# Router keys from VectorE's products of raw tokens, with the third group routed earlier and W1 fetched by the sync engine

### Which function is being tuned?

```python
x = _layer_norm(src + attn, ln1_g, ln1_b)          # attn: 16 heads of 8, softmax, projected by Wo
keys = (x @ router_w + router_b)[..., 0]
expert_idx = jnp.remainder(jnp.floor(keys).astype(jnp.int32), N_EXPERTS)
for e in range(N_EXPERTS):
    h = jax.nn.relu(x @ W1[e] + b1[e])             # 128 -> 512
    y = h @ W2[e] + b2[e]
    ff_out = ff_out + jnp.where((expert_idx == e)[..., None], y, 0.0)
return _layer_norm(x + ff_out, ln2_g, ln2_b)
```

### What was edited?

The key is computed from r1, the tokens before their norm. With rstd and the scaled mean from GpSimd's coefficients, key = rstd * (r1 . (ln1_g * router_w)) less the mean's part, plus constants. ln1_g * router_w is made a diagonal by ACT in the layers, and PE's product of ones with it gives every partition a copy (`rw_bc`), together with the two sums that the constants need. DVE computes the products and their sums (`dot`), and `route` makes the key with three small instructions. `back_to_cols`, `xa_cols` and `router` go.

Order: for groups 0 and 1, `route` moves from t = 1 to t = 0, `ranks` and `places` from t = 2 to t = 1, `finish_first` from t = 0 to t = 1. Group 2's first norm, dot and route stand behind the loop, ahead of `attended(14)`; its ranks on PE stand ahead of `weighted(15)`, its places ahead of `attended(15)`. Group 3's route stands in round 1 of the experts, its places in round 2, its steering at the end of round 3. On GpSimd the counts of groups 0 and 3 and the scatter of group 0 come earlier.

SP fetches W1 in between its row loads, the first two of a phase ahead of the phase's wait for the scatter; each waits until its buffer is free (`hid_p`). In phases 0 and 1 ACT takes three relu chunks of four, DVE one. A diff of the core:

```diff
+        weighed = sb("weighed", [P, TPC, P])
+        dots = sb("dots", [P, TPC])
+        diag = sb("diag", [P, P + 2])
+        rw_bc = sb("rw_bc", [P, P + 2])
...
+        def act_chunks(i):
+            return 3 if i < first_slot[-2] else 2
+
         def hidden_half(i, c):
-            half, at = divmod(c, FC // 2)
+            half = c >= act_chunks(i)
+            at = c - act_chunks(i) * half
             return bank[2 * (i % 2) + half][:, at * P:(at + 1) * P]
...
-            for i in range(NS):
-                b = phase_of(i)
-                if i == first_slot[b]:
-                    sp.wait_ge(s["steer_r"], b + 1)
-                    for g in range(PHASES[b - 1][0] + 1 if b else 0, PHASES[b][0] + 1):
-                        sp.wait_ge(scattered[g], 16 * TPC)
+
+            def tile_rows(i):
                 row = sp.value_load(steer[0:1, 2, i:i + 1], min_val=0, max_val=ROWS - P)
                 sp.dma_start(sorted_tile(i), table.ap()[bass.ds(row, P), :]).then_inc(tile_in[i], 16)
+
+            def tile_w1(i):
+                at = sp.value_load(steer[0:1, 1, i:i + 1], min_val=0, max_val=(NE - 1) * P)
+                wait(sp, "hid_p", i - W1_BUFS + 1)
+                sp.dma_start(w1_of[:, i % W1_BUFS, :],
+                             w1.rearrange("e d f -> (e d) f")[bass.ds(at, P), :]).then_inc(w1_in[i % W1_BUFS], 16)
+
+            for b in range(len(PHASES)):
+                begin, end = first_slot[b], first_slot[b + 1]
+                sp.wait_ge(s["steer_r"], b + 1)
+                tile_w1(begin)
+                tile_w1(begin + 1)
+                for g in range(PHASES[b - 1][0] + 1 if b else 0, PHASES[b][0] + 1):
+                    sp.wait_ge(scattered[g], 16 * TPC)
+                for i in range(begin, begin + 3):
+                    tile_rows(i)
+                for i in range(begin + 2, end):
+                    tile_w1(i)
+                    if i + 1 < end:
+                        tile_rows(i + 1)
             sp.wait_ge(s["out_done"], 16 * NS)
...
+            pool.memset(ones_f[:, :], 1.0).then_inc(s["consts"], 1)
...
             own_queries(2)
             add_bias(3)
             residual(2)
+            running_counts(0)
             coefficients(3, 0)
             skip_rows(3)
-            running_counts(0)
+            scatter_rows(0)
             own_keys(3)
             coefficients(4, 1)
             own_queries(3)
-            scatter_rows(0)
             residual(3)
             running_counts(1)
             scatter_rows(1)
@@ -621,6 +644,7 @@
             running_counts(2)
             scatter_rows(2)
             coefficients(6, 1)
+            running_counts(NG - 1)
...
-                if p == 0:
-                    running_counts(NG - 1)
                 if p == 1:
                     scatter_rows(NG - 1, 2, 4)
...
-            def back_to_cols(g):
-                pe.wait_ge(s["xh1_r"], g + 1)
-                for t in range(TPC):
-                    last = turn(bank[5][:, t * P:(t + 1) * P], pay[:, TPC * g + t, 0:P])
-                last.then_inc(s["xh1T_p"], 1)
-
-            def router(g):
-                pe.wait_ge(s["xaT_s"], g + 1)
-                if g == 0:
-                    pe.wait_ge(s["rw_in"], 16)
-                for t in range(TPC):
-                    last = pe.matmul(bank[5][:, t:t + 1], xaT[:, t * P:(t + 1) * P], rw_s[:, :],
-                                     start=True, stop=True)
-                last.then_inc(s["key_p"], 1)
...
+                    pe.wait_ge(s["consts"], 1)
+                    pe.wait_ge(s["diag_r"], 1)
+                    pe.matmul(bank[4][:, P:2 * P + 2], ones_f[:, :], diag[:, :], start=True, stop=True).then_inc(s["bvo_p"], 1)
...
-                    router(g - 2)
+                    ranks(g - 2)
                 if t == 2 and 1 <= g < NG - 1:
                     turn_xn(g + 1)
-                if t == 2 and g >= 2:
-                    ranks(g - 2)
...
-                if t == 0 and g >= 2:
-                    back_to_cols(g - 2)
...
             weighted(NT - 2, 0)
-            back_to_cols(NG - 2)
             turn_tile(1)
             step(2 * NT + 2)
             weighted(NT - 2, 1)
             choose(0)
             hidden(0)
-            router(NG - 2)
+            ranks(NG - 2)
             weighted(NT - 1, 0)
             weighted(NT - 1, 1)
             for i in range(NS):
                 if i + 2 < NS:
                     turn_tile(i + 2)
-                if i == 0:
-                    ranks(NG - 2)
                 if i + 1 < NS:
                     choose(i + 1)
                     hidden(i + 1)
                 if i == 0:
                     project(NG - 1)
-                if i == 2:
-                    back_to_cols(NG - 1)
                 output(i)
                 if i == 2:
-                    router(NG - 1)
-                if i == 3:
                     ranks(NG - 1)
...
+                if j == 2:
+                    act.wait_ge(s["rw_in"], 16)
+                    act.activation(diag[:, P:P + 1], rw_s[:, :], ACT.Identity, scale=col(R_G1)).then_inc(s["prep_cols"], 1)
+                    act.activation(diag[:, P + 1:P + 2], rw_s[:, :], ACT.Identity, scale=col(R_B1LN))
+                    act.wait_ge(s["prep_cols"], 4)
+                    act.activation(diag[:, 0:P], ident[:, :], ACT.Identity, scale=diag[:, P:P + 1]).then_inc(s["diag_r"], 1)
...
-            def xa_cols(g):
-                act.wait_ge(s["xh1T_p"], g + 1)
-                act.activation(xaT[:, :], bank[5][:, :], ACT.Identity, scale=col(R_G1),
-                               bias=col(R_B1LN)).then_inc(s["xaT_s"], 1)
...
-            def fetch(i):
+            def choose(i):
 
                 if i in first_slot[:-1]:
                     act.wait_ge(s["steer_r"], phase_of(i) + 1)
-                at = chosen[i] = act.value_load(steer[0:1, 1, i:i + 1], min_val=0, max_val=(NE - 1) * P)
-                act.dma_start(w1_of[:, i % W1_BUFS, :],
-                              w1.rearrange("e d f -> (e d) f")[bass.ds(at, P), :]).then_inc(w1_in[i % W1_BUFS], 16)
...
-                for c in range(FC // 2):
+                for c in range(act_chunks(i)):
...
+            def dot(g):
+
+                wait(dve, "dots_r", 2 * g)
+                dve.tensor_tensor(weighed[:, :, :], r1[:, :, :], rw_bc[:, 0:P].unsqueeze(1).to_broadcast([P, TPC, P]),
+                                  ALU.mult).then_inc(s["dots_r"], 1)
+                dve.wait_ge(s["dots_r"], 2 * g + 1)
+                dve.tensor_reduce(dots[:, :], weighed[:, :, :], AX.X, ALU.add).then_inc(s["dots_r"], 1)
...
-                dve.wait_ge(s["key_p"], g + 1)
-                ch.then(dve.tensor_scalar(key[:, :], bank[5][:, 0:TPC], rb_bc[:, :], None, ALU.add))
+                dve.wait_ge(s["norm_co_r"], FIRST_NORM[g] + 1)
+                dve.wait_ge(s["dots_r"], 2 * g + 2)
+                ch.mark(dve.tensor_tensor(key[:, :], dots[:, :], norm_co[:, 1, 0, :], ALU.mult))
+                ch.then(dve.tensor_scalar(key0[:, :], norm_co[:, 1, 1, :], rw_bc[:, P:P + 1], rw_bc[:, P + 1:P + 2],
+                                          ALU.mult, ALU.subtract))
+                ch.then(dve.tensor_tensor(key[:, :], key[:, :], key0[:, :], ALU.subtract))
...
+            ch.then(dve.tensor_copy(rw_bc[:, :], bank[4][:, P:2 * P + 2]))
+            ch.then(dve.tensor_tensor(rw_bc[:, P + 1:P + 2], rw_bc[:, P + 1:P + 2], rb_bc[:, :], ALU.add))
...
                     attended(ch, n - 3)
-                if t == 0 and g >= 2:
+                if t == 1 and g >= 2:
                     finish_first(g - 2, first)
-                if t == 3 and g >= 1:
+                if t == 3 and 1 <= g < NG - 1:
                     first = first_norm(g - 1, FIRST_NORM[g - 1])
                 if n:
                     maxima(n, 1)
@@ -1556,13 +1561,20 @@
                 if n == 1:
                     front_rows(1)
                     SharedNorm(FRONT_NORM[1], 0, x1_tile)
+                if t == 3 and 1 <= g < NG - 1:
+                    dot(g - 1)
+                if t == 0 and g >= 2:
+                    route(ch, g - 2)
                 if t == 1 and g >= 2:
-                    route(ch, g - 2)
+                    places(ch, g - 2)
                 if t == 2 and g >= 2:
-                    routed(g - 2)
+                    steered(g - 2)
+            first = first_norm(NG - 2, FIRST_NORM[NG - 2])
             attended(ch, NT - 3)
+            dot(NG - 2)
+            route(ch, NG - 2)
+            attended(ch, NT - 2)
             finish_first(NG - 2, first)
-            attended(ch, NT - 2)
 
             chosen = {}
...
-                    route(ch, NG - 2)
+                    places(ch, NG - 2)
                     attended(ch, NT - 1)
+                    steered(NG - 2)
                 if i == 0:
-                    routed(NG - 2)
                     first = first_norm(NG - 1, FIRST_NORM[NG - 1])
+                    dot(NG - 1)
+                if i == 1:
```

(10 more changed lines are left out.)

28 lines of the change are left out of this document (10 added, 18 removed).

### What does the profiler show before the change?

How to read it: one execution, slowest core, us unless ns; L and a number is a source line. 1 busy time by engine, 2 the same in 40 slices (tenths; PEclk the granted TensorE clock), 3 DMA queues, 4 the chain that set the end, 5 groups by cost and what they waited for, 6 DMA issues and landing times.

```text
span 339.6 us, 7329 instructions
## 1 busy us (share of the span) xinstructions
PE 261.7 (77%) x2365; PEld 177.2 (52%) x2365; DVE 241.7 (71%) x668; ACT 187.2 (55%) x400; POOL 167.6 (49%) x362
## 2 busy tenths in 40 slices
PE   1576758768777684796999999999889697769960
PEld 1233535535545562263565556555545586669850
DVE  5997888888888887464476598577842577738781
ACT  2224689699797987436657557556434213314420
POOL 2314676576565745514552565375330072755765
PEclk9999779799797997579999999999976969959995
DMA  4899930000000000000000000001033135466400
GB/s 146 206 340 336 331 83 2 1 0 2 0 0 4 1 0 2 0 0 2 2 0 6 0 3 2 2 2 65 33 87 118 34 98 154 129 185 188 145 25 21
DMA packets 22012, 23.37 MB, mean 69 GB/s; under 512 B 1842, under 2 KB 18639, under 8 KB 21975
## 3 DMA queue, kind: packets, MB, share of 16 engines
q1 hardware_dynamic: 17862, 14.74, 15.0%
q10 hardware_dynamic: 2736, 4.98, 5.1%
q0 software_dynamic: 1376, 3.18, 2.6%
HBM read 10.80 MB, written 12.29 MB: 68 GB/s over the span
## 4 chain that ended last, share of the span: by engine, by line
PE 36%; DVE 32%; POOL 14%; issue 10%; ACT 2%; DMA 2%; DVEq 2%; POOLq 1%; SPq 0%; ACTq 0%
PE scores L804 8%; PE bank L853 7%; POOL ln_tmp L464 5%; DVE pair_st L1314 5%; DVE early L1308 4%; PE bank L661 3%; DVE mneg L1432 3%; PE scores L820 2%; DVE h_fwd L1579 2%; PE scores L687 2%; DVE early L353 2%; DVE early L1326 2%; PE scores L824 1%; PE bank L778 1%; POOL sorted_rows L571 1%
## 5 line engine op out<-in xcount | busy, mean ns | idle before, releaser
L1432 DVE TENSOR_REDUCE mneg<-scores 128x8 bf16<-128x1024 f32 x32 | 38.9, 1219 | 31.7 <-PE scores L804 31.7
L1155 ACT ACTIVATE probs<-scores 128x1024 f32<-128x1024 f32 x32 | 33.0, 1030 | 29.7 <-PE scores L824 29.5
L1308 DVE TENSOR_TENSOR_SCAN early<-a_both,bank 128x512 f32<-128x512 f32 x32 | 38.8, 1212 | 4.3 <-issue 3.9
L439 POOL TENSOR_SCALAR a_both<-early 128x508 f32<-128x508 f32 x32 | 19.6, 614 | 35.2 <-ACT early L1057 31.2
L661 PE MATMUL bank<-ident,early 128*128 128x128 f32 x136 | 25.5, 320 | 7.6 <-DVE early L353 3.0
L700 PE MATMUL scores<-ident,early 128*128 128x128 f32 x64 | 17.0, 330 | 15.4 <-DVE early L1326 14.5
L464 POOL TENSOR_TENSOR ln_tmp<-ln_tmp,minus_half 128x8 f32<-128x8 f32 x16 | 26.4, 1649 | 1.3
L1057 ACT ACTIVATE early<-scores,gate_wT 128x512 f32<-128x512 f32 x28 | 19.9, 712 | 11.7 <-issue 4.4
L661 PEld LDWEIGHTS bank<-ident,early 128*128 128x128 f32 x136 | 18.9, 165 | 11.5 <-DVE early L353 3.8
L1067 ACT ACTIVATE early<-bank,pair_co 128x128 f32<-128x128 f32 x64 | 24.4, 488 | 0.6 <-POOLq L472 0.6
L700 PEld LDWEIGHTS scores<-ident,early 128*128 128x128 f32 x64 | 10.4, 171 | 26.8 <-issue 26.8
(11 more groups left out here) (234 smaller groups left out, 729.0 us busy)
## 6 DMA issues: line engine op xcount, KB each, us to landing
sorted_rows<-blank SPq DMA_DIRECT2D x1, 8710.0 KB, 32.0
w_of<-in_L_ffn_W_dram ACTq DMA_DIRECT2D x19, 256.0 KB, 2.9
late<-sorted_rows SPq DMA_DIRECT2D x15, 130.0 KB, 2.4
x_rows<-in_x_dram SPq DMA_DIRECT2D x4, 256.0 KB, 3.1
w_s<-in_L_ffn_W_dram SPq DMA_DIRECT2D x4, 256.0 KB, 4.2
x_rows<-sorted_rows SPq DMA_DIRECT2D x4, 130.0 KB, 3.0
ctx_rows<-in_ctx_dram SPq DMA_DIRECT2D x1, 256.0 KB, 3.3
ctx_rows<-in_L_ffn_b_dram SPq DMA_DIRECT2D x1, 256.0 KB, 32.0
```

Of the source, the lines that this page charges most:

```text
L1155: act.activation(probs[:, n % 2, :, :].rearrange("p (i h j) q -> p h i j q", i=2, j=4)[:, h], exp_banks, ACT.Exp, scale=SCALE).then_inc(s[ ...
L1308: dve.tensor_tensor_scan(out_s, a, b, 0.0, ALU.mult, ALU.add).then_inc(s["s_ready"], 1)
L1432: dve.tensor_reduce(mneg[:, n % 2, h::2, 0:4], high_banks if max_at(n, h) else low_banks, AX.X, ALU.max, negate=True).then_inc(s["mx_r"], 1)
```

### What were the times without the change?

| | us |
|---|---|
| median of three runs | 341.66 |
| lowest and highest | 338.56, 342.65 |
| the profiled execution | 341.3 |
| its span, first to last instruction | 339.6 |

### What was predicted before the run?

No engine bounds the whole: the loop is PE's, then a chain decides when phase 2's rows land. -1.65 - 4.7 - 7.7 + 3.7 = -10.4 us from 341.3 gives 330.9, say 331; range 324 to 340.

### Faster or slower?

New time over old: 0.971, so faster.

The change makes the kernel faster: 330.08 us (median of four runs, 329.64 to 331.08) against 342.15, ratio 0.971 with a 95% interval of 0.966 to 0.975. The prediction said 331, 324 to 340. In a second set of runs the two stood at 331.3 and 340.8, ratio 0.973 (0.968 to 0.977). Ratios and intervals here leave out executions that took over 1.5% longer than the fastest of their kernel. The profiled execution of the changed kernel has 329.64 us, its span 327.9.

A forecast was written before the change was run, and what follows sets the result against it.

The forecast's parts named there:

- A: Start to the last maximum of the attention loop: 1.65 us less, from +0.6 - 0.85 - 1.4.
- B: Last maximum to the end of attended(15): 18.76 to 14.1 us, 4.7 less.
- C: End of attended(15) to the mask of group 3: 17.43 to 9.7 us, 7.7 less.
- D: Mask of group 3 to rows in SBUF: 13.85 to 17.5 us, 3.7 more; bounds 14.8 and 20.
- E: After the rows land, ten expert tiles and two leftovers: 39.8 us, no change.
- certain by order: In the loop: project(2) without its wait saves 0.85 us, first_norm(2) behind the last maximum saves 1.4.
- call it even: In the loop: PE's 3.8 us saved set against waits for ranks in tiles 9 and 13; bounds -3.8 and +2.3.
- (1): Rival: PE at half clock after all between last maximum and attended(15); +4 us, 335; chance 0.18.
- (2): Rival: SP's two loads per tile bound phase 2; ten tiles lose 3 us, 334; chance 0.10.
- (3): Rival: dots held by GpSimd, 1.04 us each, two on the path and one in the loop; 333 to 335; chance 0.10.
- (4): Rival: the early mask is eaten by three more rounds of 2.19 us between mask and rows; 337.5; chance 0.09.
- (5): Rival, slower: waits for ranks in tiles 9 and 13 drop PE's clock through the loop, seven tiles +17 us; 352; chance 0.05.

The follow-up runs named there:

- ranks0_later: Changed kernel with ranks(0) and places(0) moved one tile later, from tile 9 to tile 10; ratio 0.980 to the kernel before the change.
- after: The changed kernel in its first set of runs and its profile; 330.08 us, ratio 0.971 to the kernel before the change.
- norm_behind_alone: Kernel before the change with one step of it alone: first_norm(2) behind the last maximum of the last tile; ratio 0.991 to the kernel before.
- norm_ahead: Changed kernel with first_norm(2) put back between the two maxima of the last tile; ratio 0.988 to the kernel before the change.
- w1_act: Changed kernel with W1 fetched by ScalarE in the order of the kernel before, only row tiles on SP; ratio 0.975 to the kernel before.
- rows_first: Changed kernel with the first row tile ahead of the second W1 in SP's queue, last phase only; median 326.6 us, ratio 0.960 to the kernel before.
- scatter_whole: Changed kernel with the second pair of group 3's scatters ahead of spread(1); ratio 0.972 to the kernel before the change.
- after_again: The changed kernel itself, unchanged, in a second set of runs; 331.3 us, ratio 0.973 to the kernel before the change.
- best1: Changed kernel with rows_first, scatter_whole, group 0's route, ranks and places behind tile 9's maxima, tile 1's register load earlier, steered(2) behind dot(3); ratio 0.981 to before.
- best2: Changed kernel with rows_first, scatter_whole, group 0's route, ranks and places behind tile 9's maxima, GpSimd's order refitted; median 327.0 us, ratio 0.959 to before.

### Why was the prediction right?

The net of -10.4 became -11.7. Of the five stretches A and B gave 2.7 more than forecast, C, D and E 1.4 less, so part of the agreement is luck: errors of both signs. The mechanisms are told apart below.

**A, -1.65 predicted, -3.1 measured.** The two terms "certain by order" held to 0.05: first_norm(2) behind the last maximum 1.4 (1.43), project(2) without its wait 0.85 (the second maximum of tile 14 comes 2.45 behind the first, 3.25 before: 0.80). The exchange of 3.8 against two waits, "call it even", came to +0.28 from the first maximum of tile 8 to that of tile 14. That it came out even is luck: ranks0_later shows that the wait for ranks took no time of its own, and finish_first(0), which the sum left at its length, fell from 3.31 to 1.11 (at 206.65 in after), since GpSimd's passes over 512 columns no longer lie beside it. Not in the sum were 0.74 between tiles 14 and 15, where DVE no longer has the four steps of places(1) (0.76 from 241.37 in the kernel before), and that in other executions the lower clock of tiles 9 and 10 takes 2.3 back. The +0.6 of the constant's matmul is 0.43 in the trace (L927 at 144.75, values(0) at 145.18) and is lost in the variation ahead of tile 8, which came 0.44 earlier in this execution.

**B, -4.7 predicted, -5.9 measured.** "Full clock -3.6": 3.52 in norm_behind_alone. The kernel before has one profile only, and the same wait can leave the clock up (norm_ahead), so how often its executions pay these 3.5 is not known. What was mis-sized is ScalarE: that it loses the fetch was costed at nothing, under E, where it waits for PE. In B it does not, and w1_act puts 1.48 on it. The rest, -0.9 -0.9 +0.7, is then 12.82 - 15.23 + 1.48 = -0.93 against -1.1, if the parts add.

**C, -7.7 predicted, -6.9 measured.** The chain is the one forecast, instruction by instruction (its terms add to 9.6, not 9.7). Longer by 0.85: DVE stands 1.01 ahead of relu(1), where 1.4 had been counted for gathered(0) and a register load together (0.85 + 1.01). The register load of tile 1 lies there, but hidden(1) also ends only 0.31 ahead of that relu, so the load alone is not the price. And route(3) waits 0.59 for coefficients that were to lie beside dot and gathered; 0.36 of it is their first step, held beside the product (0.56 for 0.20).

```profile
262.97 0.35 DVE L1591 TENSOR_SCALAR h_fwd<-scores,b_at 128x128 f32<-128x128 f32 x1 [1.01 <-PE scores L976]
```

Where the 6.9 come from is read from the traces; no run separates the keys from the order. first_norm(3) starts 5.96 behind attended(15) in the kernel before and 3.81 in the kernel after (2.15), and from there to the mask it is 11.48 before and 6.74 after (4.74), with transposes, xaT and router gone and route(3) a round earlier (DVE before, then after):

```profile
274.45 0.69 DVE L1447 TENSOR_TENSOR gate_wT<-bank,xnb 128x512 f32<-128x512 f32 x1
```

```profile
263.24 0.68 DVE L1439 TENSOR_TENSOR gate_wT<-bank,xnb 128x512 f32<-128x512 f32 x1
```

**D, +3.7 predicted, +4.0 measured.** The releaser was right: W1(10) behind hidden(7). hidden(7) ended 14.05 behind the mask (13.5 predicted), the rows were issued at 15.3, landed at 17.8. rows_first and scatter_whole confirm it from both sides. The bound "14.8 if the wait for hidden(7) is free" was 15.76.

**E, 0 predicted, +0.3 measured**, and -0.6 in after_again. What the forecast did not have: in the three kernels where PE waits under 0.7 ahead of E (rows_first, best1, best2) E is 38.2 to 38.4, at a clock of 1.00 from its start; in the others, with waits of 1.66 to 5.22, it is 39.3 to 40.1, in no order by the wait.

**The rivals.** (1) half clock in B: not in either profile of the changed kernel; in norm_behind_alone, without the wait, the clock stays at 1.00, and norm_ahead shows that the wait alone need not bring the fall. (2) SP the bound of phase 2: refuted by w1_act, where E is as in after_again. (3) Dots held: the four products took 0.68 to 0.69, the reductions 0.69 in after; they hold GpSimd instead. The L1401 of the prediction's evidence read one tile and four coefficients per row, not two tiles, so they were no sign for a product of two. (4) gain eaten in D: 4.0 of 15.95, as forecast. (5) The clock through the loop: its first step happens, in four of the nine executions seen, for two tiles and 2.3 us, not for seven tiles and 17.

### To carry to other kernels

A step moved ahead on one engine helps as far as the queues behind it are moved too: here 4 us of 16 were lost behind the mask, half of them (2.07) in a row load that stood behind a weight fetch on SP, and turning those two round gave over 1% more. Before a wait is priced, ask what the engine would wait for next: with ranks out of the way PE stood the same 2 us for DVE. And an engine that looks idle over a kernel has stretches where it isn't: the same fetches from ScalarE left phase 2 as it was (E) and cost 1.5 us between the last exponents (B).
